# Products of field pairs on one Trainium2 core: 45 of the 276 pairs by a copy on ACT and a product on POOL, with PSUM in four units

**Trace summary.** One profiled execution on the slowest core, in us unless ns is written; L12 is line 12 of the kernel. 1 busy time (PEld: TensorE's weight loads), 2 busy tenths in 40 slices (PEclk: granted clock), 3 DMA queues, 4 the chain that ended last, 5 costly groups with the idle time before them and its releaser, 6 DMA issues.

```text
span 786.1 us, 10074 instructions
## 1 busy us (share of the span) xinstructions
PE 685.0 (87%) x3648; PEld 350.2 (45%) x3648; DVE 680.0 (87%) x992; ACT 52.6 (7%) x66; POOL 0.7 (0%) x6
## 2 busy tenths in 40 slices
PE   5898899996999998799888988899999889998884
PEld 3444444444444444444444445444444444444441
DVE  2889998886988899698999877998889998888895
ACT  1000000000000000000000000000000000000000
POOL 0000000000000000000000000000000000000000
PEclk9999999998999999899999998999999999999997
DMA  9999999998999999899999997999999999989998
GB/s 363 415 430 429 426 422 423 429 422 365 417 412 413 424 434 424 344 379 414 424 411 430 422 426 299 420 415 407 428 427 430 414 426 395 424 377 383 382 385 355
DMA packets 29411, 319.70 MB, mean 407 GB/s; under 512 B 3264, under 2 KB 3264, under 8 KB 12992
## 3 DMA queue, kind: packets, MB, share of 16 engines
q1 hardware_dynamic: 24624, 294.14, 88.8%
q10 hardware_dynamic: 4752, 25.17, 8.2%
HBM read 29.88 MB, written 289.41 MB: 406 GB/s over the span
## 4 chain that ended last, share of the span: by engine, by line
DVE 48%; PE 32%; issue 18%; DMA 1%; DVEq 0%; ACT 0%
DVE out_sb L262 48%; PE slot L202 26%; PE slot L184 6%; DMA x_sb<-x_dram 1%; DVEq L256 0%; ACT xt_sb L148 0%; DVEq L72 0%; DVEq L255 0%; DVEq L112 0%
## 5 line engine op out<-in xcount | busy, mean ns | idle before, releaser
L262 DVE TENSOR_TENSOR out_sb<-slot,x_sb 128x704 f32<-128x704 f32 (+14 forms) x992 | 680.0, 743 | 97.5 <-PE slot L202 77.6
L202 PE MATMUL slot<-w_sb,xt_sb 64*128 64x288 f32 (+11 forms) x3264 | 634.4, 490 | 84.2 <-DVE out_sb L262 64.8
L202 PEld LDWEIGHTS slot<-w_sb,xt_sb 64*128 64x128 f32 x3264 | 308.4, 189 | 408.3 <-DVE out_sb L262 319.7
L148 ACT COPY xt_sb<-slot 128x512 f32<-128x512 f32 x65 | 51.3, 789 | 691.2 <-PE slot L184 688.3
L184 PE MATMUL slot<-identity,x_sb 128*128 128x128 f32 x384 | 57.3, 286 | 6.1 <-DMA x_sb<-x_dram 6.1
L184 PEld LDWEIGHTS slot<-identity,x_sb 128*128 128x128 f32 x384 | 41.8, 143 | 16.0 <-issue 14.0
L148 ACT ACT_TABLE_LOAD x1 | 1.3, 1283 | 1.7 <-PEq L285 1.7
L176 POOL TENSOR_SCALAR_AFFINE_SELECT identity<-identity 128x128 f32<-128x128 f32 x1 | 0.3, 292 | 0.2 <-POOL identity L174 0.2
L174 POOL MEMSET identity<- 128x128 f32 x1 | 0.2, 204 | 0.3 <-POOLq L285 0.3
L285 POOL MEMSET const-bfloat16-1.0<- 128x1 bf16 x1 | 0.1, 101 | 0.0
L285 POOL MEMSET const-uint8-127<- 128x1 uint8 x1 | 0.1, 101 | 0.0
## 6 DMA issues: line engine op xcount, KB each, us to landing
out_dram<-out_sb SPq DMA_DIRECT2D x31, 2752.0 KB, 9.8
out_dram<-out_sb SPq DMA_DIRECT2D x31, 2240.0 KB, 9.9
out_dram<-out_sb SPq DMA_DIRECT2D x31, 1728.0 KB, 9.3
out_dram<-out_sb SPq DMA_DIRECT2D x31, 1216.0 KB, 7.7
out_dram<-out_sb SPq DMA_DIRECT2D x32, 896.0 KB, 7.9
x_sb<-x_dram ACTq DMA_DIRECT2D x31, 768.0 KB, 9.8
out_dram<-out_sb SPq DMA_DIRECT2D x1, 1440.0 KB, 10.1
out_dram<-out_sb SPq DMA_DIRECT2D x1, 1312.0 KB, 12.1
```

What stands on the lines that cost most here:

```text
L148: nc.scalar.copy(xt_sb[buf][:, m0:m1].rearrange("p m b -> p (m b)"), slots[slot][:, at:at + (m1 - m0) * P]).then_inc(xt_ready, 1)
L202: done = nc.tensor.matmul(*half[b], start=True, stop=True)
L262: nc.vector.tensor_tensor(out_sb[:, o:o + jn * E].rearrange("p (k c) -> p k c", k=banks), slot[:, 0:banks, 0:width], x_sb[buf][:, xj:xj + ...
```

**Timings so far.**

- time, median of 3 runs: 785.2 us (785.13 to 787.16)
- profiled execution, its own time: 787.93 us
- profiled execution, span: 786.1 us
- PE busy: 685.0 us (87%), 3648 instructions
- DVE busy: 680.0 us (87%), 992 instructions of mean 743 ns
- of PE, the transposes: 57.3 us, 384 instructions
- waits of DVE put down to issue: 13.6 us in 3, the longest 4.5
- ACT busy: 52.6 us (7%)
- POOL busy: 0.7 us
- moved by DMA: 319.70 MB, mean 407 GB/s
- share of 16 DMA engines' span: 88.8% + 8.2% + 0.1% + 0.1%
- mean granted TensorE clock: 0.982 of full speed
- chain that ended last: DVE 48%, PE 32%, issue 18%, DMA 1%

**Task.**

```python
# x: (4096, 24, 64) float32, W: (276, 64, 64) float32
i_idx, j_idx = all pairs i < j of the 24 fields   # 276 pairs, ordered by i, then j
xi = x[:, i_idx, :]
xj = x[:, j_idx, :]
y = einsum('bpe,pef->bpf', xi, W) * xj            # (4096, 276, 64) float32
```

**Patch.** The product of fields 14 to 22 (couples 7 to 11, 45 pairs, 2880 of the 17664 columns of a tile) no longer goes through DVE. ACT copies these results of PE from PSUM to `stage_sb`, and POOL multiplies them with xj and writes them to `out_sb`. PSUM is held in four units of two banks; a unit has at most one bank for each of the two fields, so that a piece has at most 8 pairs (512 columns). A tile has 18 units for DVE (36 products), 6 units for ACT and POOL (11 copies, 11 products) and 4 units of transposes (three couples each), in a fixed order in which the others stand between the DVE units. x has four buffers and is loaded three tiles ahead. A tile is stored in four chunks: fields 0 to 3, 4 to 7, 8 to 13 (75 pairs), and POOL's 14 to 22. The weights are laid out and loaded in the order of the couples. The core of the diff:

```diff
-X_BUFFERS = 6
+X_BUFFERS = 4
+UNIT_BUFFERS = 4
...
+    def units_of(m):
+        parts = -(-(F - 1 - 2 * m) // BANK_PAIRS)
         halves = []
+        for i in (2 * m, 2 * m + 1):
             partners = F - 1 - i
             cut = [-(-partners * c // parts) for c in range(parts + 1)]
             halves.append([(i, a, b - a) for a, b in zip(cut, cut[1:])])
+        return [(m, [halves[0][c], halves[1][c]]) for c in range(parts)]
+    DVE_COUPLES = range(0, 7)
+    POOL_COUPLES = range(7, COUPLES)
+    T_COUPLES = 3
+    vector_units = [u for m in DVE_COUPLES for u in units_of(m)]
+    pool_units = [u for m in reversed(POOL_COUPLES) for u in units_of(m)]
+    transpose_units = [(m, m + T_COUPLES) for m in range(0, COUPLES, T_COUPLES)]
+    others = []
+    for k, u in enumerate(pool_units):
+        others.append(("pool", k))
+        if k < len(transpose_units):
+            others.append(("transpose", k))
+    UNITS = []
+    for k in range(len(vector_units)):
+        UNITS.append(("vector", k))
+        if k % 2 and others:
+            UNITS.append(others.pop(0))
+    UNITS += others
+    assert len(UNITS) % UNIT_BUFFERS == 0
...
-    CHUNKS = [(0, 4), (4, 8), (16, F - 1), (12, 16), (8, 12)]
+    CHUNKS = [(0, 4), (4, 8), (8, 14)]
+    POOL_CHUNK = (14, F - 1)
+    FIRST_CHUNKS = [[(0, 2), (2, 4)], [(4, 6), (6, 8)], [(8, 14)]]
+    W_CUTS = [0, BANK, W_FIRST[1], W_FIRST[2], W_FIRST[3], W_FIRST[4], W_FIRST[6], W_FIRST[7], W_COLS]
+    X0_FIELDS = 2 * T_COUPLES
...
-        slots = [ctx.enter_context(nc.psum_tensor(f"slot{s}", [P, 2 * BANK], fp32)) for s in range(4)]
+        stage_sb = sb("stage_sb", [P, pool_cols])
+        unit_ps = [ctx.enter_context(nc.psum_tensor(f"unit{s}", [P, 2, BANK], fp32)) for s in range(UNIT_BUFFERS)]
...
@@ store, on SP
             def store(tile, buf, loads, first, left):
                 for n, fields in enumerate(CHUNKS):
                     for i0, i1 in FIRST_CHUNKS[n] if first else [fields]:
-                        last = max(s for s, step in enumerate(steps) if i0 <= 2 * step[0] < i1) + 1
-                        sp.wait_ge(scaled, tile * PRODUCTS + products_to[last])
+                        last = max(u for u, (m, _) in enumerate(vector_units) if i0 <= 2 * m < i1)
+                        sp.wait_ge(scaled, tile * SCALED + scaled_to(last))
                         cols = pair_cols(i0, i1)
                         sp.dma_start(out_tiles[tile, :, cols], out_sb[:, cols]).then_inc(stored[n], 16)
+                sp.wait_ge(pooled, (tile + 1) * POOLED)
+                cols = pair_cols(*POOL_CHUNK)
+                sp.dma_start(out_tiles[tile, :, cols], out_sb[:, cols]).then_inc(pool_stored, 16)
...
@@ tile_program, on ACT
                 if left >= AHEAD_LOADS:
                     if not first:
-                        act.wait_ge(scaled, tile * PRODUCTS)
+                        act.wait_ge(scaled, tile * SCALED)
+                        act.wait_ge(pooled, tile * POOLED)
                     load_x(tile + AHEAD_LOADS, (buf + AHEAD_LOADS) % X_BUFFERS)
-                if left:
-                    for k, (s, (h, at, couples)) in enumerate(sorted(AHEAD.items())):
-                        evacuate(groups_before(tile + 1) + k + 1, (buf + 1) % 2, couples, 2 * (s % 2) + h, at)
+                for at, (kind, k) in enumerate(UNITS):
+                    s = at % UNIT_BUFFERS
+                    if kind == "pool":
+                        act.wait_ge(pool_ready, tile * POOLS + k + 1)
+                        if not first:
+                            act.wait_ge(pooled, (tile - 1) * POOLED + pooled_to(k))
+                        for n, (u, h, _, _, jn) in enumerate(pool_pieces):
+                            if u == k:
+                                nc.scalar.copy(stage_sb[:, stage_at[n]:stage_at[n] + jn * E],
+                                               unit_ps[s][:, h, 0:jn * E]).then_inc(staged, 1)
+                    elif kind == "transpose" and left:
+                        evacuate(tile + 1, k, (buf + 1) % 2, s)
...
@@ tile_program, on POOL (new)
+            def tile_program(tile, buf, loads, first, left):
+                if first:
+                    pool.wait_ge(x_first, 16)
+                pool.wait_ge(x_loaded[buf], 16 * loads)
+                if not first:
+                    pool.wait_ge(pool_stored, 16 * tile)
+                for n, (u, h, i, j0, jn) in enumerate(pool_pieces):
+                    pool.wait_ge(staged, tile * POOLED + n + 1)
+                    o = (FIRST_PAIR[i] + j0) * E
+                    xj = (i + 1 + j0) * E
+                    nc.gpsimd.tensor_tensor(out_sb[:, o:o + jn * E], stage_sb[:, stage_at[n]:stage_at[n] + jn * E],
+                                            x_sb[buf][:, xj:xj + jn * E], ALU.mult).then_inc(pooled, 1)
...
@@ multiply and tile_program, on PE
+            def multiply(unit, s, buf, ready):
+                m, pieces = unit
                 for h, (i, j0, jn) in enumerate(pieces):
+                    if jn:
+                        rows = slice(h * HALF, (h + 1) * HALF)
+                        col = W_FIRST[m] + j0 * E
+                        done = nc.tensor.matmul(unit_ps[s][:, h, 0:jn * E], xt_sb[buf][rows, m, :],
+                                                w_sb[rows, col:col + jn * E], start=True, stop=True)
+                done.then_inc(ready, 1)
+            def free(kind, k, tile):
+                if kind == "vector":
+                    pe.wait_ge(scaled, tile * SCALED + scaled_to(k))
+                elif kind == "pool":
+                    pe.wait_ge(staged, tile * POOLED + pooled_to(k))
+                else:
+                    pe.wait_ge(xt_ready, (tile + 1) * TRANSPOSES + k + 1)
...
+                for at, (kind, k) in enumerate(UNITS):
+                    s = at % UNIT_BUFFERS
+                    if first and at == 1:
                         pe.wait_ge(x_loaded[0], 16)
+                        for g in range(1, TRANSPOSES):
+                            transposes(g, 0, g)
+                    if kind == "transpose" and not left:
+                        continue
+                    if first and at < UNIT_BUFFERS:
+                        pe.wait_ge(xt_ready, at + 1 if at < 2 else TRANSPOSES)
+                    elif at < UNIT_BUFFERS:
+                        free(*UNITS[at - UNIT_BUFFERS], tile - 1)
+                        if at == 0:
+                            pe.wait_ge(xt_ready, (tile + 1) * TRANSPOSES)
+                    elif left or UNITS[at - UNIT_BUFFERS][0] != "transpose":
+                        free(*UNITS[at - UNIT_BUFFERS], tile)
+                    else:
+                        free(*UNITS[at - 2 * UNIT_BUFFERS], tile)
+                    if kind == "transpose":
+                        if k == 0:
                             pe.wait_ge(x_loaded[(buf + 1) % X_BUFFERS],
                                        16 * (loads + (1 if buf == X_BUFFERS - 1 else 0)))
+                        transposes(k, (buf + 1) % X_BUFFERS, s)
+                        continue
+                    unit = (vector_units if kind == "vector" else pool_units)[k]
+                    if first:
+                        m, pieces = unit
+                        end = W_FIRST[m] + max(j0 + jn for _, j0, jn in pieces) * E
+                        for n in range(len(w_loaded)):
+                            if W_CUTS[n] < end and W_CUTS[n + 1] > W_FIRST[m] + pieces[0][1] * E:
+                                pe.wait_ge(w_loaded[n], 16)
+                    multiply(unit, s, buf % 2, vector_ready if kind == "vector" else pool_ready)
...
@@ tile_program, on DVE
+                if first:
+                    dve.wait_ge(x_first, 16)
+                dve.wait_ge(x_loaded[buf], 16 * loads)
+                chunk = 0
+                for n, (u, h, i, j0, jn) in enumerate(vector_pieces):
+                    if chunk < len(CHUNKS) and i == CHUNKS[chunk][0] and j0 == 0:
+                        if not first:
+                            dve.wait_ge(stored[chunk], 16 * (tile - 1 + len(FIRST_CHUNKS[chunk])))
+                        chunk += 1
+                    if h == 0:
+                        dve.wait_ge(vector_ready, tile * VECTORS + u + 1)
+                    s = UNITS.index(("vector", u)) % UNIT_BUFFERS
                     o = (FIRST_PAIR[i] + j0) * E
                     xj = (i + 1 + j0) * E
-                    banks = -(-jn // BANK_PAIRS)
-                    width = jn * E // banks
-                    slot = slots[2 * (s % 2) + h][:].rearrange("p (k c) -> p k c", k=2)
-                    nc.vector.tensor_tensor(out_sb[:, o:o + jn * E].rearrange("p (k c) -> p k c", k=banks),
-                                            slot[:, 0:banks, 0:width],
-                                            x_sb[buf][:, xj:xj + jn * E].rearrange("p (k c) -> p k c", k=banks),
-                                            ALU.mult).then_inc(scaled, 1)
```

(106 more changed lines are left out.)

16 lines of the change are left out of this document (1 added, 15 removed).

**Outcome.** The edit saved 0.52% of the run time.

| | before | after |
|---|---|---|
| time, median of 5 runs | 785.7 us | 782.1 us (781.59 to 782.38) |
| ratio after / before | | 0.9948, 95% interval 0.9933 to 0.9962 |
| profiled execution, its own time / span | 787.93 / 786.1 us | 781.59 / 779.8 us |
| DVE busy | 680.0 us (87%) | 581.9 us (75%) |
| PE busy | 685.0 us (87%) | 655.1 us (84%) |

A forecast was written before the change was run, and what follows sets the result against it. The prediction took DMA to become the bound: 763 us for the bytes at 419 GB/s (737 us at 434 GB/s) plus about 7 us for filling and the last store, ending near 768 us, range 750 to 797 us.

The forecast's parts named there:

- The direction and the bound: Whole kernel: faster, chance 0.64; the engines would gain 85 us if DMA allowed it, but DMA becomes the bound.
- The rate: DMA transfers: at 407/0.971 = 419 GB/s the bytes alone take 763 us, at 434 GB/s 737 us.
- the term for filling and draining: Start and end of the run: about 7 us added to the bytes for filling and a larger last store.
- three waits that the prediction read the wrong way: Kernel before: three waits of DVE for stores, 13.6 us, go with slower slices; some 12 us lost.
- The gain on the engines: Each tile: DVE work falls from 21.25 to about 18.6 us, PE needs 20.0 us; 85 us gained if DMA allowed.
- The strongest way to the other side: Every tile: DVE and PE wait for stores; ten or more tiles losing 4 us give about 810 us; slower 0.25.
- slow each other: At SBUF: POOL and DVE slowing each other would also make the kernel slower; no size or chance of its own.

**Why the prediction was right or wrong.**

**The direction and the bound were right.** The prediction said that the engines would gain far more than the DMA engines would let through, and that the DMA engines would become the bound. With every store cut in half, the kernel before took 768.5 us and the changed one 629.0 us, so the engines gained 139 us. With the compute of all tiles but the first left out, the same loads and stores took 764.0 us. The changed kernel needs 782.1 us. **That is the main cause of the small result: the change shortened the chain of the engines from 768.5 to 629 us, and the DMA engines, which need 764 us for the same transfers with the engines idle, kept all but 3.6 us of it.** In the trace the gain shows as a new wait: DVE waits 125.1 us for stores, in most tiles 3 to 4.6 us at the head.

**The rate was right.** The prediction put 763 us on the bytes, from 407 GB/s at 97% busy. In the traces the packets took 764 us before and 766 us after, so they took no less time because DVE was ahead. (The whole run without compute also took 764 us, by chance: there the packets took 752 us and the rest was idle.)

**The step that failed is the term for filling and draining: "I add about 7 us", and then a time of 768 us.** If the packets take 764 us of a span of 786.1 us, all that could be won at that rate was the 22 us in which the DMA engines stood idle, and the question was how much of it would stay. The prediction had 7 us stay; measured were 14 us, and another 1.8 us of the time lie outside the span: 766 + 14 + 2 = 782. The idle time from 60 to 740 us did vanish, as the sum implied (the DMA engines' busy share rose from 0.97 to 1.00). But 7.2 us stood in the first 60 us (share 0.88, before 0.99) and about 6 us in the last 39.8 us, where the packets took 33.5 us. The start, which had cost next to nothing, now ate half of what the middle gained. The sum of 763 and 7 is 770, not 768, besides.

**What went away in the middle was three waits that the prediction read the wrong way.** Before the change DVE stood still three times for 4.5 us where the loop of six tiles jumps back, and behind these waits the DMA engines were idle for 13 us. The prediction priced them well, at some 12 us, but took them for waits of DVE for the stores and so for a danger that the change would multiply. They are not: a store of the first chunk landed about 10 us after its issue, long before the next tile, and with every store cut in half the three waits shrank from 13.6 to 3.4 us and did not go away. After the change the DMA engines show no such gap. That fits the longer queue of stores (a store lands 16 to 17 us after its issue, 8 to 10 us before), but no run changed the queue alone. What the engine waits for at the jump, the profile does not say.

**What made the start long was in the diff and was not read.** The third unit of a tile (a unit is the work that fills one pair of PSUM banks) is now one of couple 11, and its weights lie in the part that is loaded last. In tile 0 PE waits 8.3 us for them, the first store goes out at 23.3 us instead of 17.9 us, and the rate from 20 to 25 us falls to 197 GB/s. With those weights loaded third the kernel took 778.2 us, so this is 4 us of the 14 us by which the prediction was off. Of the longer idle time at the end no cause was tried.

**The gain on the engines was mis-sized.** The prediction took only DVE's loss of work, 2.65 us a tile or 85 us, for the gain. By its own figures, PE with 20.0 us a tile would set the pace against 24.5 us, which makes 144 us; measured were 139 us with half stores, and PE busy for 96% of the span. Of the 139 us, DVE is busy for 104 us less (680.2 to 576.4 us) and idle for 36 us less (86.5 to 50.8 us of the spans of 766.7 and 627.2 us), most of it waiting for PE (72.7 to 41.2 us). As nothing of this was let through, the error did not reach the time.

**The offload was taken for the part that matters, and it is not.** With the 45 pairs back on DVE and the rest of the change kept, the kernel took 776.1 us, 6 us less than with the offload, and moved 419 GB/s from 60 to 740 us, against 418 with it and 409 before. The regrouped PSUM, buffers and stores are what brought the time down. Of the 6 us that the offload costs, about 4 us are the size of the wait for POOL's weights, by the run that loads them early; the rest has no cause shown. Which of the regrouped parts carries the DMA engines through the waits at the jump was not separated, and neither was the offload tried alone in the kernel before.

**The strongest way to the other side came true in form but not in time.** The prediction feared that DVE, ahead of the stores, would wait in every tile and PE with it, at a lower clock. Both happened: the mean granted clock fell from 0.982 to 0.912, which is, by estimate, some 4 us a tile at 0.50. It cost nothing that can be seen: from 60 to 740 us the DMA share is 1.00, and the run with all products on DVE, at a clock of 0.97 there, moved 419 GB/s against 418 at 0.92. The chain of the engines needs 629 us of the 782 us, and the slow matmuls fell into that slack. DVE and POOL did not slow each other either: DVE's product of 512 columns took 685 ns both with POOL at work and without, and 680 ns before.

**What stays open.** With the engines idle the same transfers ran at 429 GB/s, 11 more than with them, worth 17 us. It is not the length of the queue (three stores in flight instead of four gave 429 GB/s again), and not POOL and ACT's staging (419 GB/s without them). That it is the traffic of DVE and PE at SBUF is an inference and was not tried. The two times with half stores are of one execution each; at differences of 139 and 153 us this does not matter, for the 17 us before it might.

**What to carry to other kernels.**

When an engine and the DMA engines are both near 90% or more, work out first what the second limit takes alone. Here the transfers alone took 764 of 785 us, so no change to the engines that leaves the transfers and their start as they are had more than some 21 us to gain, whatever it took off DVE. Then ask where the idle time of the DMA engines lies: here 13 of 22 us stood behind three short waits of DVE, and the changed kernel, with a longer queue of stores, shows no such gap. In a kernel bound by stores, look at the first store and the last: an order of work that is harmless in the steady state can ask in the first tile for weights that are loaded last, and nothing later hides it. Where two limits lie so close, how they are coupled can matter more than the work of either: here the regrouped PSUM units, buffers and stores brought 10 us with all products still on DVE, and the offload on top of them took 6 us back.

**What the runs showed of the hardware.**

Loads and stores together held 429 GB/s for 680 us with the engines idle. The Trainium skill, "DMA: Bandwidth & Descriptors", section "Where 436 GB/s comes from", gives a ceiling of 435 GB/s for the 16 ports of SBUF; the 429 GB/s agree with it, and by this figure, as an estimate, there was no more than 1.5% left to find in the transfers themselves. The same section says that for transfers between HBM and SBUF the HBM side binds, at about 358 GB/s; these were such transfers, on one core alone, and the measured 429 GB/s decide against it here.

POOL needed 864 ns for a product of 320 columns, DVE 479 ns, a factor of 1.8. The Trainium skill, "GPSIMD Engine Reference", section "4.1 Engine selection", says that POOL is about twice as slow on two-input work, and section "8. Key points" that it contends with DVE instructions that read two inputs from SBUF or use a 2-port mode. DVE's products here read one input from PSUM, and the runs agree that there is no contention in that case: DVE's product of 512 columns took 685 ns with POOL busy for 32% of the time and 685 ns with POOL idle.

The granted clock of TensorE fell from 1.00 (2.4 GHz) to 0.50 (1.2 GHz) after PE had run no matmul for 2.2 us at the head of a tile; in another tile, at 61 us, it stayed at 1.00 after 1.0 us without one. It was 0.50 from 394 to 398 us and 1.00 again from 400 us, and in the next tile 0.50 from 418 to 422 us and 1.00 from 424 us.

Where a loop of the engines' programs jumps back, DVE stood still: 4.5 us each time in the kernel before (three jumps, 145 us apart), 4.5 to 5.2 us with four tiles to a loop and all products on DVE (six jumps, 95 us apart), and 3.4 us in all three jumps together with half of each store. So the wait was shorter with less to move by DMA; what is waited for is not shown.
